# Two transformer layers on one core: keys, values and residual held in SBUF from the projection on, sums widened by a shuffle and divided inside the attention

**Profile.** One profiled execution on the slowest core, in us unless ns is written; L12 is line 12 of the kernel. 1 busy time (PEld: TensorE's weight loads), 2 busy tenths in 40 slices (PEclk: granted clock), 3 DMA queues, 4 the chain that ended last, 5 costly groups with the idle time before them and its releaser, 6 DMA issues. The chain is left out here.

```text
span 4047.1 us, 60992 instructions
## 1 busy us (share of the span) xinstructions
PE 3529.8 (87%) x22104; PEld 1283.0 (32%) x22104; DVE 1010.6 (25%) x2094; ACT 3055.4 (75%) x3002; POOL 246.8 (6%) x185
## 2 busy tenths in 40 slices
PE   7599999999999999999974696699899998996297
PEld 3222222222222222222223363323233232234154
DVE  6500000000000000000026434512324123136642
ACT  3499999999999999999951112499899998992011
POOL 0000000000000000000010341000000000001043
PEclk9799999999999999999987898899999999998599
DMA  6700003000110003000021345712212122014133
GB/s 207 195 12 12 14 14 60 14 14 11 37 41 14 8 15 66 8 14 14 10 77 59 94 105 160 218 26 49 50 33 55 28 45 56 14 28 137 38 101 72
DMA packets 154760, 225.14 MB, mean 56 GB/s; under 512 B 23312, under 2 KB 97680, under 8 KB 152208
## 3 DMA queue, kind: packets, MB, share of 16 engines
q1 hardware_dynamic: 142160, 204.19, 18.3%
q0 software_dynamic: 12288, 16.79, 2.4%
HBM read 127.30 MB, written 76.55 MB: 50 GB/s over the span
## 5 line engine op out<-in xcount | busy, mean ns | idle before, releaser
L866 ACT ACTIVATE a_probs<-a_scores 128x1024 f32<-128x1024 f32 (+1 forms) x1756 | 1861.5, 1473 | 35.9 <-PE a_scores L846 35.7
L826 PE MATMUL a_sums<-a_probs,a_values 128*32 128x512 f32 x8192 | 1104.7, 612 | 6.4 <-ACT a_probs L866 3.0
L866 ACT ACTIVATE b_probs<-b_scores 128x1024 f32<-128x1024 f32 (+1 forms) x908 | 967.6, 1305 | 48.0 <-PE b_scores L846 22.0
L846 PE MATMUL a_scores<-a_q_split,a_k_split 50*128 50x512 f32 x4096 | 869.2, 460 | 92.2 <-ACT a_probs L866 44.2
L846 PEld LDWEIGHTS a_scores<-a_q_split,a_k_split 50*128 50x128 f32 x4096 | 375.2, 186 | 1038.6 <-ACT a_probs L866 861.5
L826 PE MATMUL b_sums<-b_probs,b_values 128*32 128x512 f32 (+3 forms) x4608 | 578.0, 582 | 5.8 <-ACT b_probs L866 3.6
L846 PE MATMUL b_scores<-b_q_split,b_k_split 50*128 50x512 f32 (+3 forms) x2304 | 464.8, 443 | 91.5 <-ACT b_probs L866 40.3
L888 DVE COPY a_out_sb<-a_sums 128x512 f32<-128x512 f32 x32 | 22.1, 691 | 1764.7 <-PE a_sums L826 1764.7
L846 PEld LDWEIGHTS b_scores<-b_q_split,b_k_split 50*128 50x128 f32 x2304 | 214.9, 189 | 564.6 <-ACT b_probs L866 430.8
L902 DVE TENSOR_TENSOR b_scores<-b_scores,b_band 128x256 f32<-128x256 f32 (+2 forms) x560 | 181.3, 397 | 684.1 <-PE b_scores L846 683.4
L826 PEld LDWEIGHTS a_sums<-a_probs,a_values 128*32 128x32 f32 x8192 | 161.9, 108 | 355.6 <-issue 333.6
(11 more groups left out here) (315 smaller groups left out, 1919.5 us busy)
## 6 DMA issues: line engine op xcount, KB each, us to landing
qk_parts<-a_part SPq DMA_DIRECT2D x64, 256.0 KB, 3.2
qk_parts<-b_part SPq DMA_DIRECT2D x64, 256.0 KB, 3.4
a_k_split<-qk_parts SPq DMA_DIRECT2D x96, 128.0 KB, 4.3
a_w<-in_w SPq DMA_DIRECT2D x24, 512.0 KB, 5.2
b_k_split<-qk_parts SPq DMA_DIRECT2D x96, 128.0 KB, 4.3
b_w<-in_w SPq DMA_DIRECT2D x24, 512.0 KB, 4.9
a_X<-in_x SPq DMA_DIRECT2D x16, 512.0 KB, 7.9
values<-a_v SPq DMA_DIRECT2D x8, 1024.0 KB, 4.0
```

Source lines behind the costliest of these rows:

```text
L826: last = nc.tensor.matmul(sums[h * 2 * HD:(h + 1) * 2 * HD, lo:lo + w], values[:, k, h * 2 * HD:(h + 1) * 2 * HD], probs[trip % PROBS][:, ...
L846: last = nc.tensor.matmul(scores[t % DEPTH][:, at:at + w], k_split[head_rows(h, ROWS), h // 2, k * P:(k + 1) * P], q_split[head_rows(h, RO ...
L866: nc.scalar.activation(probs[t % PROBS][:, 0:n * QW], scores[t % DEPTH][:, 0:n * QW], ACT.Exp).then_inc(exp_done, 1)
```

**Starting point.**

| what | value |
|---|---|
| time, median of 3 | 4055.18 us (4040.78 to 4055.34) |
| the profiled execution: its own time, its span | 4048.96 us, 4047.1 us |
| granted TensorE clock, mean | 0.938 |
| busy: PE, ACT, DVE, POOL | 3529.8, 3055.4, 1010.6, 246.8 us |
| one reciprocal of 128x512 (L892) | 3.35 us, 32 in each layer |
| one copy of the sums (L888) | 0.69 us, 32 in each layer |
| landing of a store of query and key parts in layer a (median) | 3.2 us |
| layer a's projection: DVE waits for the norms of PE (L421, from 20 to 170 us of the span) | 22.9 us in 7 waits |
| layer b: end of the projection to first scores, PE idle (L846) | 32.1 us |
| layer b: PE idle before the first output product (L1046) | 18.8 us |

**Task.**

```python
x = x + attn_a(layernorm(x))    # q, k rotated; softmax(q k / 4) v @ Wu.T + bu
x = x + ffn(layernorm(x))       # each expert takes its 512 best tokens: silu(x W1) * (x W3) @ W2 * softmax(top scores)
x = x + attn_b(layernorm(x))    # causal, plus bias[clip(key - query, -128, 128)] per head; qkv and output biases
x = x + ffn(layernorm(x))
# in attn:  dot = q k^T / sqrt(16);  att = softmax(dot);  out = (att v) @ W_out + b_out
```

**Modification.**

- X, the queries' two buffers, the values, `num` and the first chunk of the keys are held from the projection on; the other chunks of the keys, the weights of `close` and the two buffers of the sums from the attention on. `rden` goes; `find_shift` uses `num` for its keys, and the projection uses it for the two parts that it stores.
- The projection loads the first chunk of keys and values after its step 3, and the queries of the first two blocks after its steps 4 and 5. Its end waits for the stores of values and shift, not for those of the queries and keys. Layer b goes through its blocks in falling order. The order of ACT's work in a step changes.
- DVE reads the sums by a copy and by a shuffle that spreads the 16 rows of softmax sums over the 32 rows of a head; the reciprocal is taken in place, and a product three trips later divides. Four transfers a step then bring the results to `num`, instead of eight.
- Weights, bias and the bias addition of POOL move into `attend`. `close` finishes the last one or two steps (`late`).

```diff
+WIDEN = [i % HD for i in range(2 * HD)]
...
-        parts = [S.sb(f"part{i}", [P, 2, 4, QW], F32R) for i in range(2)]
-        v = S.sb("v", [P, 2, VT, HEADS, 2 * HD])
-        zero = S.sb("zero", [SHIFTS * HEADS, N])
+        parts = [L["num"][:, i, :].bitcast(F32R).rearrange("p (b m n) -> p b m n", b=2, m=4) for i in range(2)]
+        v = [S.sb(f"v{i}", [P, VT, HEADS, 2 * HD]) for i in range(2)]
+        zero = S.sb("zero", [SHIFTS * HEADS, QW])
...
-            sp.dma_start(shift_dram.rearrange("s h n -> (s h) n"), zero[:, :]).then_inc(shift_stored, 16)
+            for c in range(steps):
+                sp.dma_start(shift_dram[:, :, c * QW:(c + 1) * QW].rearrange("s h n -> (s h) n"), zero[:, :]).then_inc(shift_stored, 16)
...
                 if rope and c + 2 < steps:
                     load_tables(c + 2)
-            for b in range(2):
-                n = len(range(b, steps, 2))
-                sp.wait_ge(stored[b], 16 * 8 * n)
-                sp.wait_ge(v_stored[b], 16 * n)
-            sp.wait_ge(shift_stored, 16)
+                if c == 3:
+                    for early in range(2):
+                        sp.wait_ge(stored[early], 16 * 8)
+                        sp.wait_ge(v_stored[early], 16)
+                    load_chunk(sp, L, qk_dram, v_dram, 0, first_chunk)
+                if c in (4, 5):
+                    block_at = slice(at[c - 4] * QW, (at[c - 4] + 1) * QW)
+                    load_queries(sp, q_split[:, c - 4], qk_dram, 0, block_at, queries_here[c - 4])
+            sp.wait_ge(shift_stored, 16 * steps)
+            for c in range(steps):
+                sp.wait_ge(v_stored[c], 16)
...
                 if c >= 1:
-                    high(c - 1)
+                    if rope:
+                        high(c - 1)
+                    leave(c)
                     take_values(c - 1, 1)
-                    leave(c)
                 if c + 1 < steps:
                     take(c + 1, 0)
+                    take(c + 1, 1)
                 squares(c)
                 take_values(c, 0)
-                if c + 1 < steps:
-                    take(c + 1, 1)
                 if c + 2 < steps:
                     root(c + 2)
-            high(steps - 1)
+                if not rope:
+                    high(c)
+            if rope:
+                high(steps - 1)
             take_values(steps - 1, 1)
...
+            for odd in range(2):
+                nc.gpsimd.memset(k_split[first_chunk][odd * HALF + SHIFT_ROW:odd * HALF + LAST_TERM, :, :].bitcast(F32),
+                                 1.0).then_inc(first_ones, 1)
+                pool.wait_ge(first_ones, odd + 1)
...
+def load_chunk(sp, L, qk_dram, v_dram, g, c):
+
+    VW = GROUP * 2 * HD
+    load_keys(sp, L["k_split"][c], qk_dram, g, slice(c * KEYS * P, (c + 1) * KEYS * P), L["keys_here"][c])
+    tiles = slice(c * KEYS, (c + 1) * KEYS)
+    sp.dma_start(L["values"][:, tiles, :], v_dram[:, tiles, g * VW:(g + 1) * VW]).then_inc(L["keys_here"][c], 16)
...
-    late_trip = next(t for t in range(T) if not any(is_near[t + 1:t + 4]))
+    quiet = [t for t in range(T) if not any(is_near[t + 1:t + 4])]
+    late_trip = [quiet[0], next(t for t in quiet if t >= quiet[0] + 4)][2 - LATE:]
+    trip_for = {s: invert_trip(s) for s in steps if s not in late}
+    divide_trip = {s: min(t + 3, max(t, ended[s + 2]) if s + 2 < QC else T - 1) for s, t in trip_for.items()}
+    late_divide = [t + 3 for t in late_trip]
...
-            sp.wait_ge(inverted, LATE + n + 1)
-            for h in range(GROUP):
-                half, at = divmod(g * GROUP + h, HEADS // 2)
-                rows = slice(at * HD, (at + 1) * HD)
-                sp.dma_start(rden[rows, half, cols], inverse[2 * h * HD:(2 * h + 1) * HD, s % 2, :]).then_inc(stored[s % 2], 16)
-                sp.dma_start(num[rows, half, cols], out_sb[(2 * h + 1) * HD:(2 * h + 2) * HD, s % 2, :]).then_inc(stored[s % 2], 16)
...
+            sp.wait_ge(divided, LATE + n + 1)
+            store_sums(sp, L, g, s, cols)
...
             load_block(0)
-            for c in load_order:
-                load_chunk(0, c)
-                if c == load_order[0]:
-                    load_block(1)
+            load_block(1)
+            for i, c in enumerate(load_order):
+                if i >= 1:
+                    for made in (2 * i, 2 * i + 1):
+                        sp.wait_ge(L["stored"][made], 16 * 8)
+                    load_chunk(sp, L, qk_dram, v_dram, 0, c)
+            sp.dma_start(wu[:, :, :], w["out"]).then_inc(weights, 16)
+            sp.dma_start(bias[:, 0, :], w["b_out"]).then_inc(weights, 16)
+            sp.dma_start(wg[:, :, :], wg_dram).then_inc(weights, 16)
             for n in range(GROUPS * QC):
                 g, s = divmod(n, QC)
...
                     load_block(n + 2)
-                if n >= 1:
+                if 1 <= n <= GROUPS * QC - LATE:
                     store_step(sp, n - 1)
-            store_step(sp, GROUPS * QC - 1)
-            for b in range(2):
-                sp.wait_ge(stored[b], 16 * (GROUPS * per_half * 2 * GROUP + 1))
+            sp.wait_ge(weights, 48)
...
+            pool.wait_ge(weights, 48)
+            for c in range(QC):
+                if c >= 1:
+                    pool.wait_ge(based, c)
+                nc.gpsimd.tensor_tensor(X[:, c * R:(c + 1) * R, :], X[:, c * R:(c + 1) * R, :], bias[:, :, :].to_broadcast([P, R, 256]),
+                                        ALU.add).then_inc(based, 1)
+            pool.wait_ge(based, QC)
...
-                    dve.wait_ge(stored[s % 2], (g * per_half + s // 2) * (16 * 2 * GROUP) + 16)
+                    dve.wait_ge(stored[s % 2], (g * per_half + s // 2) * (16 * GROUP) + 16)
                     dve.wait_ge(tile_done, g * TILES + tiles_before[s + 1])
-                    nc.vector.tensor_copy(out_sb[:, s % 2, :], sums[:, :]).then_inc(out_read, 1)
+                    nc.vector.tensor_copy(out_sb[:, s % 2, :], sums[:, :])
+                    nc.vector.stream_shuffle(inverse[:, s % 2, :], sums[:, :], WIDEN).then_inc(out_read, 1)
 
                 def invert(s, read):
                     dve.wait_ge(out_read, g * QC + read)
-                    nc.vector.reciprocal(inverse[:, s % 2, :], out_sb[:, s % 2, :]).then_inc(inverted, 1)
+                    nc.vector.reciprocal(inverse[:, s % 2, :], inverse[:, s % 2, :]).then_inc(inverted, 1)
+
+                def divide(s, done):
+                    dve.wait_ge(inverted, g * QC + done)
+                    nc.vector.tensor_tensor(out_sb[:, s % 2, :], out_sb[:, s % 2, :], inverse[:, s % 2, :], ALU.mult).then_inc(divided, 1)
...
-                        if t == invert_trip(s):
+                        if trip_for.get(s) == t:
                             invert(s, s + 2)
-                    if t == late_trip:
-                        for s in late:
+                        if divide_trip.get(s) == t:
+                            divide(s, LATE + s + 1)
+                    for i, s in enumerate(late):
+                        if t == late_trip[i]:
                             invert(s, 1)
+                        if t == late_divide[i]:
+                            divide(s, i + 1)
...
+def store_sums(sp, L, g, s, cols):
+
+    for h in range(GROUP):
+        half, at = divmod(g * GROUP + h, HEADS // 2)
+        sp.dma_start(L["num"][at * HD:(at + 1) * HD, half, cols],
+                     L["out_sb"][(2 * h + 1) * HD:(2 * h + 2) * HD, s % 2, :]).then_inc(L["kept"][s % 2], 16)
...
-            sp.dma_start(X[:, tiles(0), :], rows(source, 0)).then_inc(loaded[0], 16)
-            sp.dma_start(wu[:, :, :], w["out"]).then_inc(weights, 16)
-            sp.dma_start(bias[:, 0, :], w["b_out"]).then_inc(weights, 16)
-            sp.dma_start(wg[:, :, :], wg_dram).then_inc(weights, 16)
-            for c in range(1, steps):
-                sp.dma_start(X[:, tiles(c), :], rows(source, c)).then_inc(loaded[c], 16)
             for c in range(steps):
+                if c < len(late):
+                    sp.wait_ge(divided, c + 1)
+                    store_sums(sp, L, GROUPS - 1, late[c], cols(late[c]))
                 sp.wait_ge(added, c + 1)
-                sp.dma_start(rows(target, c), X[:, tiles(c), :]).then_inc(x_stored, 16)
+                sp.dma_start(rows(target, at[c]), X[:, tiles(c), :]).then_inc(x_stored, 16)
                 sp.wait_ge(xn_ready, c + 1)
...
-                dve.wait_ge(based, c + 1)
+                if c < len(late):
+                    half = late[c] % 2
+                    nc.vector.reciprocal(inverse[:, half, :], inverse[:, half, :]).then_inc(inverted, 1)
+                    dve.wait_ge(inverted, c + 1)
+                    nc.vector.tensor_tensor(out_sb[:, half, :], out_sb[:, half, :], inverse[:, half, :], ALU.mult).then_inc(divided, 1)
                 dve.wait_ge(products, c + 1)
                 nc.vector.tensor_tensor(X[:, tiles(c), :], X[:, tiles(c), :], py[:, b], ALU.add).then_inc(added, 1)
...
```

(76 more changed lines are left out.)

123 lines of the change are left out of this document (61 added, 62 removed).

**Effect.** The kernel now needs 1.6% less time.

The changed kernel takes 3986.01 us (median of 4, 3982.16 to 3992.14) against 4048.7 us of the kernel before on the same chip (4055.18 was the median of three; a fourth execution took 4042.23); the ratio is 0.9842 with a 95% interval of 0.9824 to 0.9861. The two profiled spans are 4047.1 and 3990.4 us, 56.7 us apart; the changed kernel's profile is of the slowest of its four executions.

What follows compares the result with a forecast made beforehand. The prediction took the two attentions, where ACT is busy almost all the time, to bound the kernel. From 4055 us it took 23 and 46 for the borders and 10 for the projection, added 13: 3989 us, range 3962 to 4016.

Steps and rivals of the forecast that it cites:

- Border before the attention: Projection to attention: early loads leave two short shift rows, last stores not waited for; about 11.5 us a layer, 23 in all.
- Border and closing stage after the attention: Attention to closing stage: earlier residual add, bias addition moved, 3 us for a late inversion; together about 46 us gained.
- The residual add: After the attention's last product: first residual add at about 2082.5 us instead of 2100.1, a gain of 17 us.
- GpSimd's bias addition slows the first normalization: Closing stage: first normalization took 8.8 us while POOL added the bias, a later one 1.4; moving the addition gains 7.4.
- the 3 us allowed for a second one: Border after the attention in layer b: 3 us allowed for a second late inversion.
- the removed divisions gain nothing: Closing stage: removing the divisions gains nothing, since ScalarE's root is waited for behind them.
- Projection: Layer a's projection: ScalarE's new order releases the norms earlier, gaining 10 of the 22.9 us that DVE waits for them.
- The attention: Reads of the sums: shuffle holds them 0.7 us longer; with layer b's extra DVE work 0.2 us a step, 13 us cost.
- The way to slower: Reads of the sums: shuffle costs 3.35 us, sums locked, all 64 times; 214 us against 79 gained, 4190 us; slower 0.03.

**Why the prediction was right, and where two of its terms were not.**

The kernel became 62.7 us faster in the medians (56.7 between the profiles). The main cause is what went away on both sides of each layer's attention, over both layers: 26.3 us of loads and waits before it, 29.4 us between its last product and the first residual add (weights, last inversion and stores), and 17.2 us in the closing stage behind that, where GpSimd's bias addition no longer slows VectorE. A further 21.5 us comes from the order of ScalarE's work in the projection. The longer attentions take 39.0 us back.

- **Border before the attention: 23 us predicted, 26.3 measured.** The step was that 11.4 us of loads shrink to 3, and that the last stores' 3.2 us landing is not waited for. With the first loads alone put back, TensorE began 9.4 and 8.4 us later; the rest is worth 3.6 and 4.9 us. Both parts and their sizes hold, but in layer b 5.1 of the 8.4 us are lost again in the first step of the attention (see the fills below).
- **Border and closing stage after the attention: 46 us predicted, 46.6 measured.** The residual add was forecast 17 us earlier in each layer and came 16.2 and 13.2 us earlier. In layer a 6 to 7 of these are the weights, by the run that loads them in the closing stage again; in layer b only 1.1. What is left is taken as the last inversion with its stores and waits, which was not tried alone; before the change SyncE issued 16 stores there in layer b, from 3657.4 to 3667.4 us, and only then the closing stage's loads. That GpSimd's bias addition slows the first normalization was forecast at 7.4 us a layer: with the addition alone put back it took 9.2 us instead of 1.4, and the stretch from last sums product to last residual add grew by 14.5 and 11.4 us. The GPSIMD Engine Reference of the Trainium skill, in its Specifications, says that GpSimd shares its SBUF interfaces with VectorE and contends with VectorE's instructions that run in a two-port mode or have two SBUF inputs. The trace agrees that the two disturb each other, with single normalizations of up to 2.43 us instead of 0.41 while GpSimd adds; it does not show the mode. Only one inversion was late in layer b too, so that the 3 us allowed for a second one was not needed. That the removed divisions gain nothing held: VectorE's wait for ScalarE's root grew from 0.34 to about 1.5 us a step, and the adds follow each other in 6.36 us in the steady part, as before.
- **Projection: 10 us predicted, 21.5 measured. This term was too small by half.** The prediction counted on 10 of the 22.9 us for which VectorE waited for the norms in layer a. The new order of ScalarE's work cut that wait to 4.6 us, and with it the clock rose: products 128x512 took 696 ns on average before and 622 after, 68.4 against 59.7 us for 128 of them. TensorE's clock was 0.91 and 0.94 between 20 and 100 us before, and 1.00 after; it is one of two levels, so 0.91 means that part of the time passed at 1.2 GHz. Its idle time between the groups of products was what went away (15.1 us of waits for ScalarE's copies before, 5.5 after). With ScalarE's old order put back and all else changed, layer a's projection took 119.1 us again (119.2 before, 101.2 with the change), at the clock of 0.91 and 0.94, so order and clock go together. The prediction had no term for the clock, and none for layer b, which gave 3.5 of the 21.5 us. "TensorE: Matmul & The Clock Gate" of the Trainium skill, in the part on the clock gate, says that the throttled state is the default and activity releases it; the windows agree.
- **The attention: 13 us of cost predicted, 39.0 measured. This is the step that failed.** It put 0.2 us on each of 64 steps, for TensorE held at the read and for VectorE's extra work in layer b together, and had no term for what lies at the attention's start. The runs and the step times split the 39 us:
  - TensorE held by the shuffle: 1.9 us a group in layer a and 1.4 in steps 1 to 4 of layer b, about 13 us in all, the whole of what the prediction had charged. When the shuffle reads the copy instead, these steps return to their old times.
  - Layer b's first step: 8.6 us. VectorE still fills tiles for 7.0 us after TensorE's first product, ahead of its first band additions, and the first exponential came 5.6 us later after the first product than before. The fills were there before, but hidden behind the loads; the change took the loads away and so uncovered them. With these fills given to GpSimd, the step takes 61.6 us, the same as before the change, and the kernel 3971.57 us. The clock has a part in it, not separated: 0.65 in the first 30 us from the first product with the change, 0.86 before it and with GpSimd filling.
  - Layer a's first step: 2.2 us. It goes with the clock, which stayed at the lower level for 18.0 us after the first product instead of 14.8; the same fills stood in two other runs that took 64.7 and 64.8 us (65.6 before, 67.8 with the change), so that it is not laid to them.
  - The last two steps of each group in layer b, about 10 us in four groups, half of it in the 6 us step: VectorE has a shuffle (0.73 us) and a product (0.69) more to do among band additions that ScalarE waits for (from the first copy of the sums on 19.5 us of such waits before, 26.2 after). Releasing TensorE earlier left the 6 us step as long (7.08 us against 6.95, and 5.69 before). That VectorE's queue is the cause is argued from this; less work on VectorE was not tried.
  - The remaining 5 us lie in the first steps of layer b's later groups, which differ between runs of the same code by up to 5 us as well; they are not laid to the change.
- **The way to slower, a shuffle as dear as a reciprocal at every read, fell.** The shuffle of 128x512 takes 0.725 us, the reciprocal 3.35. "VectorE: DVE Perf Modes" of the Trainium skill, under the rules for kernel authors, gives about 2400 ns for 32 partitions of 2048 elements whatever the permutation; a quarter of it for 512 elements, an estimate from that page, is 0.6 us, and the measured 0.725 us decides.

The total came out 3 us from the forecast by luck, since two errors of opposite sign met: 11.5 us too little gain in the projections, and 26 us too little cost in the attentions. With 4 us more at the borders and 1.3 elsewhere, the forecast gain of 66 us becomes the 56.7 us between the two profiles (66 + 11.5 - 26 + 4 + 1.3, rounded); the medians differ by 62.7. The forecast also started from 4055 us, the median of three executions, where the median of four is 4048.7.

**What to carry to other kernels.**

When a wait is taken away at a stage's border, list what ran in its shadow: here about 7 us of fills became a new wait of 5.6 us in a step that grew by 8.6, and moving them to an idle engine gave these back. Price an addition to a helping engine by the place where its queue is tightest, not by the mean step. Where TensorE's clock is below full in a dependent pipeline, reordering a neighbour's work can pay twice, once for the wait and once for the clock.

**What the runs showed of the hardware that was not expected.**

The first step of a group in layer a's attention comes in two lengths with the same code: 64.7 to 65.8 us, or 67.8 and more (up to 72.2). PE pauses for about 3 us at the border of two groups. Windows of 10 us behind that pause, in the changed kernel and then in the changed kernel with its first loads put back into the attention, whose group border has the same instructions:
```profile
632.00:642.00 10.00, 9.88 (x38) 2.54 (x36) 0.62 (x1) 8.44 (x8) 0.00 (x0) 0.50 0.58 122
```
```profile
640.00:650.00 10.00, 10.00 (x59) 2.99 (x59) 0.00 (x0) 9.28 (x9) 0.00 (x0) 0.81 0.51 109
```
In one the granted clock stays at the lower level, 1.2 GHz, for the whole window (38 products done), in the other only for part of it (59 done), and the step is 3 us shorter. In layer a the long form stands at all four groups of the changed kernel's profile, at three in the profile of the kernel before, and at none in three of the others. The four first steps together take 273.1 us with the change, 270.9 before it, and 260.3 with GpSimd's bias addition put back into the closing stage. So it hardly enters the comparison of before and after, but it moves other whole times by up to 13 us, as much as some of the effects sought here, which is why stretches were compared.
